# Plain fp32 products without high and low parts, row sums by two additions, and one ring of five units, in a graph layer on one core

## The chip, the cores and the metric

The kernel runs on one core of one Trainium2 chip. The metric is the time of the kernel on the device in microseconds (us). PE is the matrix engine, DVE the vector engine, ACT the scalar engine, POOL the general one, and SP issues most of the loads and stores.

## What is computed

`x` is 8192 x 128, `adj` (A below) 8192 x 8192, both fp32. The reference, cut to what matters:

```python
h = jnp.maximum(_layernorm(x, axis=-1), 0.0)
def _lap_mul(A, x):
    d = 1.0 / jnp.sqrt(jnp.sum(A, axis=-1))
    return d[:, None] * (A @ (d[:, None] * x))
z = _lap_mul(A, x) @ W1 + b1            # x here is h
z = jax.nn.leaky_relu(z, negative_slope=0.1)
sq = jnp.sum(z * z, axis=-1)
d2 = sq[:, None] + sq[None, :] - 2.0 * (z @ z.T)
S = jnp.exp(-jnp.sqrt(jnp.maximum(d2, 0.0) + 1e-10) / 2.0)
S = jnp.where(ranks < 4, S, 0.0)        # the 4 largest of each row
A2 = S + A
out = _lap_mul(A2, x) @ W2 + b2
return x + out
```

So `adj` (256 MB) is needed twice: for the first product with its row sums, and, after the similarities are known, for the second, since the degrees change.

## The kernel before

The engines are programmed by hand, each with its own instruction stream and with semaphores between them, so the order of work is the order in which the code issues it. `adj` is cut into 16 x 16 units (R, c) of 1 MB: 512 rows of the matrix (chunk R) by 512 columns, held as 128 partitions x 4 x 512. `acc` collects the 16 chunks of a product. The stages:

- **A**, every unit once, row by row R. DVE sums a unit into `part` (`sum_unit`, L787), POOL adds `part` to `rsum` (L648, `add_part`), PE turns the sums (`turn_sums`), and from them `dinv` and the scaled `h_all` of chunk R follow (`sums_root`, `root`, `scale_h`). A product (R, c) needs the scaled h of c, so in row R only units with c < R are multiplied. The units c = R to R + HOLD stay in held slots until their h is there (`held_pairs`) and are multiplied in row R + 1 or later, in one burst that starts with (R-1, R-1). The other units are dropped after their sum and loaded again in B. SP loads in the order of `ORDER`, each slot when its last user is done; at position 12 of a row it waits for `h_made` and stores h to DRAM. The products are plain fp32 here (L989).
- **B**, the dropped units again (91 of them). From here on every fp32 operand is split into a high part of type fp32r, made by ACT (`high`, L492), and a low part, made by DVE or POOL (`low`, L854 and L700). A product is three fp32r products, high x high, high x low and low x high (L1024 to L1026). Between them z is formed chunk by chunk (`Z_AT`), also with high and low parts `zTH` and `zTL`.
- **C**, 64 tiles t of 128 rows. PE makes 128 x 8192 similarities in four batches (`sim_batch`, L1082 to L1088), ACT copies them to `v` (L538), DVE finds the largest eight and their places (L928, L929). After each 8 tiles the degrees are refined (`distances`, `similarities`, `degrees`, `refine`) and a block of h is scaled and stored to `hs_dram`. From tile 16 on, each batch is followed by a quarter of a second-pass unit pair (`c_pair`). Sixteen more of these follow behind the last tile.
- **D**, per chunk R the second half of the second pass (columns 32 to 63 of the 64 tiles) into `g2`, the four neighbours of each row, gathered by POOL (`fetch`, L739), scaled by ACT and summed by DVE (L954), added by PE (`add_nbrs`, L1118), then W2 (`times_w2`, L1128), the scaling (L603) and the addition of x and b2 by POOL (`with_b2` L746, `finish` L752). SP waits for `o_made` before it loads `xin` of chunk R from R = 2 on (L439), and the chunk's units stand behind that in its queue.

Of the kernel before, what the change touches and what calls it, by code (L numbers as in the profile page):

```python
# [5 lines left out]
F32 = mybir.dt.float32  # L6
# [6 lines left out]
P = 128  # L13
D = 128
# [14 lines left out]
NF = 8  # L29
HOLD = 2  # L30
# [29 lines left out]
def held_slot(R, c):  # L60
    return {0: 0, 1: 1 + R % 2, 2: 3 + R % 3}[c - R]
# [33 lines left out]
FINAL_IN = _now  # L95
# [3 lines left out]
B_ROWS = [0, 12, 1, 11, 2, 10, 3, 9, 4, 8, 5, 7, 6]  # L99
# [3 lines left out]
Z_ROWS = [13, 14, 15] + B_ROWS  # L103
Z_AT = []
for _R in Z_ROWS:
    _t = B_END[_R] + 1 if _R in B_END else 4
    Z_AT.append(max(_t, Z_AT[-1] + 3) if Z_AT else _t)
Z_STEPS = Z_AT[-1] + 5
BRING = 6
# [3 lines left out]
U0 = 2 * BLK  # L113
NCU = T - U0
N0U = C
POOL_LOWS = 12
STAGES = (NCU + N0U) // C
DRING = 8
# [16 lines left out]


def gnn_kernel(nc, x, adj, W1, b1, W2, b2, out):
    ctx = ExitStack()
    with ctx:
# [10 lines left out]
        sel = sb("sel", [P, JT, P], F32R)  # L150
        xrow = sb("xrow", [P, W], F32R)
# [3 lines left out]
        S4 = sb("S4", [P, T, TOP])  # L155
        I8 = sb("I8", [P, T, 8], U32)
        top8 = sb("top8", [P, BLK, 8])
        dist = sb("dist", [P, BLK, TOP])
        rt = sb("rt", [P, 4, BLK])
        selp = sb("selp", [P, 4, 4])  # L160
        selm = sb("selm", [P, 4])
# [3 lines left out]
        w2s = sb("w2s", [P, D])  # L165
        b2bc = sb("b2bc", [P, D])


        with ExitStack() as first:
            unit_mem = [sb(f"unit{i}", [P, JT, W], F32, first) for i in range(11)]  # L170
            h_all = sb("h_all", [P, T, D], F32, first)
            unit_mem += [sb(f"unit{i}", [P, JT, W], F32, first) for i in range(11, 14)]
            rsum = sb("rsum", [P, 2, W], F32, first)
            part = sb("part", [P, 2, W], F32, first)
            lt = sb("lt", [P, W], F32, first)
            tmpl = sb("tmpl", [P, 2 * P], F32, first)
            w1s = sb("w1s", [P, D], F32, first)

        rest = ExitStack()
        with rest:  # L180
            itemH = sb("itemH", [P, 2, 2, W], F32R, rest)
            itemL = sb("itemL", [P, 2, 2, W], F32R, rest)
            hsH = sb("hsH", [P, BLK, D], F32R, rest)
            hsL = sb("hsL", [P, BLK, D], F32R, rest)
            with ExitStack() as simspace:
                zTH = sb("zTH", [P, N], F32R, simspace)
                zTL = sb("zTL", [P, N], F32R, simspace)
                with ExitStack() as second:
                    sb("h_again", [P, T, D], F32, second)
                    bring = sb("bring", [P, BRING, 2, W], F32, second)  # L190
                    dgs = sb("dgs", [P, JT, P], F32, second)
                    drow = sb("drow", [P, W], F32, second)
                    wt = sb("wt", [P, W], F32, second)
                    zt = sb("zt", [P, W], F32, second)
                    zq = sb("zq", [P, W], F32, second)
                v = sb("v", [P, 2, N], F32, simspace)
                cring = sb("cring", [P, 2, 2, W], F32, simspace)
                hrow = sb("hrow", [P, BLK, D], F32, simspace)
            with ExitStack() as last:
                late = sb("late", [P, 2, N // 2], F32R, last)  # L200
                sb("late_free", [P, N], F32, last)
                dring = sb("dring", [P, DRING, 2, W], F32, last)
                nbr = sb("nbr", [P, NBUF, TOP, D], F32, last)
                nsum = sb("nsum", [P, NSUMS, D], F32, last)
                ot = sb("ot", [P, 2, JT, D], F32, last)
                xin = sb("xin", [P, 2, JT, D], F32, last)
        hs2H = late[:, 0].rearrange("p (t d) -> p t d", d=D)
        hs2L = late[:, 1].rearrange("p (t d) -> p t d", d=D)

        fifo = [unit_mem[i] for i in (0, 1, 2, 3, 4, 11, 12, 13)]  # L210
        held = [unit_mem[i] for i in range(5, 11)]
# [12 lines left out]
        zz = [ctx.enter_context(nc.psum_tensor(f"zz{i}", [P, 2 * W], F32)) for i in range(3)]  # L224
# [13 lines left out]
        held_loaded = [sem(f"held_loaded{i}") for i in range(6)]  # L238
# [18 lines left out]

        b_loaded = [sem(f"b_loaded{i}") for i in range(BRING)]
        h_ready = sem("h_ready")
        l_ready = sem("l_ready")  # L260
        pool_l_ready = sem("pool_l_ready")
        pair_done = sem("pair_done")
        hsh_ready = sem("hsh_ready")
        hsl_ready = sem("hsl_ready")
# [7 lines left out]
        zh_made = sem("zh_made")  # L272
        zq_made = sem("zq_made")
        zl_made = sem("zl_made")
# [7 lines left out]
        c_loaded = [sem(f"c_loaded{i}") for i in range(2)]  # L282
# [6 lines left out]
        hrow_loaded = sem("hrow_loaded")  # L289
        hrow_made = sem("hrow_made")  # L290
        hs_stored = sem("hs_stored")
        unit_added = sem("unit_added")

        d_loaded = [sem(f"d_loaded{i}") for i in range(DRING)]
        late_h = sem("late_h")
        late_l = sem("late_l")
        nbr_loaded = [sem(f"nbr_loaded{i}") for i in range(NBUF)]
        nbr_scaled = sem("nbr_scaled")
        nsum_made = sem("nsum_made")
        nsum_used = sem("nsum_used")  # L300
# [24 lines left out]
        def pair_src(R, c, k):  # L325
            return adj[R][:, c * JT + 2 * k:c * JT + 2 * k + 2, :]

        NBP = 2 * NBU
        CP = 4 * NCU
        CP0 = 4 * N0U  # L330

        def wait_low(engine, g):

            if g < NBP:
                engine.wait_ge(l_ready, g + 1)
            elif g < NBP + CP + POOL_LOWS:
                engine.wait_ge(pool_l_ready, g - NBP + 1)
            else:
                engine.wait_ge(l_ready, g + 1 - CP - POOL_LOWS)

# [3 lines left out]
        def _(sp):  # L344
            for R in range(C):
# [3 lines left out]
                for pos, c in enumerate(ORDER[R]):  # L349
# [5 lines left out]
                    dst, loaded = mem_of(R, c)  # L355
                    sp.dma_start(dst[:, :, :], adj[R][:, c * JT:(c + 1) * JT, :]).then_inc(loaded, 16)
# [6 lines left out]
            for g in range(NBP):  # L363
                R, c = B_UNITS[g // 2]
                if g < BRING:
                    if g % 2 == 0:
                        u = FINAL_IN["fifo", 5 + g // 2]
                        sp.wait_ge(summed, UNIT[u] + 1)
                        sp.wait_ge(multiplied, PRODUCT_AT[u] + 1)
                else:  # L370
                    wait_low(sp, g - BRING)
                sp.dma_start(bring[:, g % BRING], pair_src(R, c, g % 2)).then_inc(b_loaded[g % BRING], 16)

            def c_load(q):
                if q == 0:
                    sp.wait_ge(xrow_made, 1)
                    sp.wait_ge(zl_made, C)
                if q > 1:
                    wait_low(sp, NBP + q - 2)
                u, k = q // 4, q % 4  # L380
                R, b = u % C, u // C
                src = adj[R][:, b * BLK + 2 * k:b * BLK + 2 * k + 2, :]
                sp.dma_start(cring[:, q % 2], src).then_inc(c_loaded[q % 2], 16)

            hrows = [0]

            def hrow_load(src):
                hrows[0] += 1
                sp.dma_start(hrow[:, :, :], src).then_inc(hrow_loaded, 16)

            def block_cols(ap, b):
                return ap[:, b * BLK:(b + 1) * BLK]

            q = 0
            for t in range(T):
                b, j = t // BLK, t % BLK
                if b and j == 1:
                    if b == 1:
                        sp.wait_ge(xrow_made, 1)
                        sp.wait_ge(zl_made, C)  # L400
                    if t >= U0 and (b - 2) % 2 == 0:
                        sp.wait_ge(hsl_ready, NBU + (b - 2) // 2 + 1)
                    if b > 1:
                        sp.wait_ge(hs_stored, 16 * (b - 1))
                    hrow_load(block_cols(h_dram, b - 1))
                if t >= U0:
# [769 lines left out]
```

## Time and profile before

| | us |
|---|---|
| median of three runs | 3480.76 (3479.13 to 3481.41) |
| the profiled execution | 3485.67 |
| its span, first to last instruction | 3483.9 |
| PE busy | 2718.9 |
| DVE busy | 2902.9 |
| ACT busy | 1477.0 |
| POOL busy | 1489.3 |

Busy times are sums over the whole span; an engine's share in one stage can be far from its mean. The stages run from 0 to 1024 (A), 1439 (B), 1469 to 2681 (C) and 2890 to 3484 us (D).

### The profile page before, as it was taken

Reading aid. Unit: us, or ns where it says so; the run is one execution under the profiler, and the core shown is the slowest. Engines: PE = TensorE matmul, PEld = TensorE weight load, DVE = VectorE, ACT = ScalarE, POOL = GpSimd, SP = SyncE. Lnnn points to the kernel's source line nnn. Section 1 sums busy time; section 2 is a strip of 40 time slices with the busy share of each in tenths; the row PEclk is TensorE's granted clock in tenths of the full one; section 3 lists DMA queues with packets and bytes.
Section 4 is the critical chain, followed back from the end, with each engine's and each line's share of the span. In section 5 each row is a group of like instructions: output and inputs, shape, how many; then the busy total and the mean of one; then the engine's idle time right before and its main releaser. Section 6 shows DMA issues by size and latency. Waiting matters only on the chain.

```text
span 3483.9 us, 28266 instructions
## 1 busy us (share of the span) xinstructions
PE 2718.9 (78%) x10064; PEld 1722.0 (49%) x10064; DVE 2902.9 (83%) x1357; ACT 1477.0 (42%) x1813; POOL 1489.3 (43%) x1068
## 2 busy tenths in 40 slices
PE   0345568789988777788799999999999657777776
PEld 0112223334445555555577767776776335555554
DVE  9999999999977666599989989998999346666665
ACT  0000000000026666544466656665665335656665
POOL 3333333333334444200145545454545225766664
PEclk9777788899999999999899999999999899999999
DMA  8576675766747777300034434333434567777766
GB/s 334 230 321 270 264 318 216 314 281 247 316 167 227 232 223 232 97 1 0 30 110 120 116 114 115 115 115 109 115 115 123 173 205 254 293 262 269 290 244 229
DMA packets 171673, 679.98 MB, mean 195 GB/s; under 512 B 20880, under 2 KB 36624, under 8 KB 138768
## 3 DMA queue, kind: packets, MB, share of 16 engines
q1 hardware_dynamic: 162768, 661.19, 53.7%
q0 software_dynamic: 8192, 16.79, 1.4%
q8 instruction: 82, 1.34, 0.2%
q14 instruction: 55, 0.45, 0.0%
q10 hardware_dynamic: 576, 0.20, 0.0%
HBM read 665.52 MB, written 12.58 MB: 195 GB/s over the span
## 4 chain that ended last, share of the span: by engine, by line
PE 37%; DVE 31%; issue 14%; ACT 8%; DMA 5%; POOL 3%; SPq 0%; ACTq 0%; DVEq 0%; POOLq 0%
DVE part L787 15%; ACT itemH L492 6%; PE zz L1086 6%; DVE itemL L854 6%; PE zz L1087 5%; PE zz L1088 5%; DVE I L929 4%; DVE top L928 4%; DMA cring<-adj_in 3%; PE pb L1024 3%; PE pb L1026 2%; PE pb L1025 2%; PE gb L1024 2%; PE zz L1082 2%; PE gb L1026 2%
## 5 line engine op out<-in xcount | busy, mean ns | idle before, releaser
L787 DVE TENSOR_REDUCE part<-unit 128x512 f32<-128x2048 f32 x240 | 867.4, 3674 | 0.0
L989 PE MATMUL gb<-unit,h_all 128*128 128x512 f32 x1088 | 539.2, 655 | 296.7 <-DMA unit<-adj_in 190.2
L538 ACT ACTIVATE v<-zz 128x1024 f32<-128x1024 f32 x512 | 524.4, 1027 | 504.1 <-PE zz L1088 451.5
L700 POOL TENSOR_TENSOR itemL<-cring,itemH 128x1024 fp32r<-128x1024 f32 x204 | 490.0, 2403 | 467.5 <-ACT itemH L492 467.5
L928 DVE MAX8 top<-v 128x8 f32<-128x8192 f32 x64 | 556.2, 8690 | 87.6 <-ACT v L538 87.6
L648 POOL TENSOR_TENSOR rsum<-rsum,part 128x512 f32<-128x512 f32 x240 | 304.7, 1269 | 632.5 <-DVE part L787 632.5
L929 DVE FIND_INDEX8 I<-top,v 128x8 uint32<-128x8192 f32 x64 | 555.9, 8685 | 0.0
L989 PEld LDWEIGHTS gb<-unit,h_all 128*128 128x128 f32 x1088 | 225.3, 211 | 596.5 <-issue 389.8
L854 DVE TENSOR_TENSOR itemL<-dring,itemH 128x1024 fp32r<-128x1024 f32 x256 | 322.2, 1259 | 194.4 <-ACT itemH L492 194.0
L1086 PE MATMUL zz<-zTH 128*128 128x512 f32 x1024 | 439.4, 429 | 0.0
L739 POOL DMA_INDIRECT nbr<-hs_dram,I x256 | 349.8, 1366 | 179.2 <-DVE nsum L954 90.4
L1087 PE MATMUL zz<-zTL,zTH 128*128 128x512 f32 x1024 | 408.8, 399 | 0.0
L1088 PE MATMUL zz<-zTH,zTL 128*128 128x512 f32 x1024 | 407.6, 398 | 0.0
L492 ACT ACTIVATE itemH<-dring 128x1024 fp32r<-128x1024 f32 x256 | 270.8, 1058 | 228.4 <-PE zz L1026 171.6
L854 DVE TENSOR_TENSOR itemL<-bring,itemH 128x1024 fp32r<-128x1024 f32 x182 | 239.6, 1328 | 142.2 <-ACT itemH L492 137.8
L1024 PE MATMUL zz<-itemH,late 128*128 128x512 f32 x512 | 222.6, 435 | 149.3 <-DVE itemL L854 138.3
L492 ACT ACTIVATE itemH<-cring 128x1024 fp32r<-128x1024 f32 x256 | 268.8, 1051 | 127.4 <-DMA cring<-adj_in 123.9
L1024 PE MATMUL pb<-itemH,hsH 128*128 128x512 f32 x512 | 223.7, 437 | 106.5 <-DVE itemL L854 61.0
L466 ACT ACTIVATE rt<-rt 128x4 f32<-128x4 f32 (+1 forms) x40 | 8.2, 206 | 639.6 <-DVE rt L795 509.5
L492 ACT ACTIVATE itemH<-bring 128x1024 fp32r<-128x1024 f32 x182 | 192.6, 1059 | 136.6 <-PE gb L1026 136.6
L1086 PEld LDWEIGHTS zz<-zTH 128*128 128x128 f32 x1024 | 196.9, 192 | 98.7 <-issue 64.3
L686 POOL TENSOR_TENSOR hsL<-h_all,hsH 128x512 fp32r<-128x512 f32 x91 | 151.9, 1669 | 193.6 <-ACT hsH L506 193.6
(115 smaller groups left out, 3849.7 us busy)
## 6 DMA issues: line engine op xcount, KB each, us to landing
unit<-adj_in SPq DMA_DIRECT2D x256, 1024.0 KB, 11.6
cring<-adj_in SPq DMA_DIRECT2D x256, 512.0 KB, 3.6
dring<-adj_in SPq DMA_DIRECT2D x256, 512.0 KB, 7.7
bring<-adj_in SPq DMA_DIRECT2D x182, 512.0 KB, 4.3
h_all<-x_in SPq DMA_DIRECT2D x16, 256.0 KB, 9.3
h_dram<-h_all SPq DMA_DIRECT2D x16, 256.0 KB, 2.2
hrow<-h_dram SPq DMA_DIRECT2D x8, 512.0 KB, 4.6
hs_dram<-hrow SPq DMA_DIRECT2D x8, 512.0 KB, 5.0
```

Source lines behind the costliest of these rows:

```text
L492: act.activation(itemH[:, g % 2], src, ACT.Copy).then_inc(h_ready, 1)
L538: act.activation(v[:, t % 2, p * 2 * W:(p + 1) * 2 * W], zz[(8 * t + p) % 3][:, :], ACT.Copy).then_inc(v_copied, 1)
L700: pool.tensor_tensor(itemL[:, g % 2], cring[:, q % 2], itemH[:, g % 2].bitcast(F32), ALU.subtract).then_inc(pool_l_ready, 1)
L787: dve.reduce_sum(dst, src.rearrange("p j w -> p w j"), AX_X).then_inc(summed, 1)
L854: dve.tensor_tensor(itemL[:, g % 2], src, itemH[:, g % 2].bitcast(F32), ALU.subtract).then_inc(l_ready, 1)
L928: step(dve.max(top8[:, j], v[:, t % 2]))
L929: dve.max_index(I8[:, t], top8[:, j], v[:, t % 2]).then_inc(top_found, 1)
L989: ins = pe.matmul(dst[:, :], h_all[:, c * JT + jt], src[:, jt], start=jt == 0 and (alone or (R, c) == FIRST_OF[R]), stop=jt == JT - 1 and ...
L1024: pe.matmul(dst, lh[e], H, start=start and e == 0, stop=False)
L1086: pe.matmul(dst[s], zTH[:, here], chunk(zTH, c), start=False, stop=False)
L1087: pe.matmul(dst[s], zTH[:, here], chunk(zTL, c), start=False, stop=False)
L1088: ins = pe.matmul(dst[s], zTL[:, here], chunk(zTH, c), start=False, stop=True)
```

## The change

The high and low parts go, with their buffers and the steps that make them. Every product from B on, and the similarities, is now one plain fp32 product. A row sum of a unit is two additions by DVE (128 x 1024, then 128 x 512) instead of one reduction. One ring of five 1 MB buffers carries all units from A to D, where there had been eight buffers in A and smaller rings of half units behind. Ten slots hold units in A instead of six (HOLD = 3), so 78 units are left for B. The held products use four PSUM banks in turn. Second-pass units are interleaved with the last 40 tiles of C, at one unit a batch, and are summed by ACT and POOL through `ptmp`; 32 more units follow behind, and D keeps 64. `finish` and `with_b2` move from POOL to DVE.

```diff
-NF = 8
-HOLD = 2
+NF = 5
+HOLD = 3
...
+CB = 5
+T0 = T - CB * BLK
+C_UNITS = [(R, 2 * b + e) for b in range(CB + 1) for R in range(C) for e in range(2)]
+NCU = 2 * C * CB
+N0U = 2 * C
...
+RING_UNITS = FIFO + B_UNITS + C_UNITS + D_UNITS
...
+            hb = [hb[0], hb[1], zwb, zdb]
...
+            def hsb_load(b):
+                if b == 0:
+                    sp.wait_ge(sq_turned, 1)
+                if b >= HSB:
+                    sp.wait_ge(unit_done, NBU + 2 * C * (b - HSB + 1))
+                if b:
+                    sp.wait_ge(hs_stored, 16 * b)
+                sp.dma_start(hsb[:, b % HSB], block_cols(h_dram, b)).then_inc(hsb_loaded, 16)
...
-                dve.reduce_sum(dst, src.rearrange("p j w -> p w j"), AX_X).then_inc(summed, 1)
+                dve.tensor_tensor(half[:, u % 2], src[:, 0:2], src[:, 2:4], ALU.add).then_inc(summed, 1)
...
+                dve.wait_ge(summed, u + 1)
+                dve.tensor_tensor(dst, half[:, u % 2, 0], half[:, u % 2, 1], ALU.add).then_inc(part_made, 1)
...
-            def multiply(g, dst, lh, ll, start, stop):
-                pe.wait_ge(h_ready, g + 1)
-                wait_low(pe, g)
-                for e in range(2):
-                    H, L = itemH[:, g % 2, e], itemL[:, g % 2, e]
-                    pe.matmul(dst, lh[e], H, start=start and e == 0, stop=False)
-                    pe.matmul(dst, lh[e], L, start=False, stop=False)
-                    ins = pe.matmul(dst, ll[e], H, start=False, stop=stop and e == 1)
-                ins.then_inc(pair_done, 1)
+            def multiply(f, dst, hs, start, stop):
+                src, loaded, count = ring_mem(f)
+                pe.wait_ge(loaded, count)
+                for jt in range(JT):
+                    ins = pe.matmul(dst, hs[jt], src[:, jt], start=start and jt == 0, stop=stop and jt == JT - 1)
+                ins.then_inc(unit_done, 1)
...
+                for k in range(4):
+                    ins = pe.matmul(dst[k], zT[:, here], chunk(zT, 4 * n + k), start=False, stop=True)
...
             for R in range(C):
...
-                for k in range(2 * BLK):
-                    g = R * 2 * BLK + k
-                    multiply(NBP + CP + CP0 + g, g2[R % 2], [hs2H[:, 2 * k], hs2H[:, 2 * k + 1]],
-                             [hs2L[:, 2 * k], hs2L[:, 2 * k + 1]], k == 0, False)
-                    if R and k == 4:
-                        add_nbrs(R - 1)
-                    if R and k == 10:
-                        times_w2(R - 1)
+                for k in range(DU):
+                    b, e = CB + 1 + k // 2, k % 2
+                    multiply(NFA + NBU + len(C_UNITS) + R * DU + k, g2[R % 2],
+                             [hsb[:, b % HSB, e * JT + jt] for jt in range(JT)], k == 0, False)
+                if R:
+                    add_nbrs(R - 1)
+                    times_w2(R - 1)
```

On DVE, in a row of A behind the first units, the order before is this (`part` and `rsum` take the sums, `rowsum` the turned ones):

```order
L787 TENSOR_REDUCE rsum<-unit 128x512
L787 TENSOR_REDUCE part<-unit 128x512 x3
L794 COPY rowsum<-sumb 128x4
L795 RECIPROCAL rt<-rowsum 128x4
L787 TENSOR_REDUCE part<-unit 128x512 x2
```

And of the change, at the same place (`half` holds the first addition's result):

```order
L637 TENSOR_TENSOR half<-fifo 128x1024
L648 TENSOR_TENSOR part<-half 128x512
L655 COPY rowsum<-sumb 128x4
L656 RECIPROCAL rt<-rowsum 128x4
L637 TENSOR_TENSOR half<-fifo 128x1024
L648 TENSOR_TENSOR part<-half 128x512
```

Each unit's one instruction has become two; what stands between the units is the same.

On PE, in C with second-pass work, the end of one batch and the start of the next before:

```order
L1086 MATMUL zz<-zTH 128x512
L1087 MATMUL zz<-zTL,zTH 128x512
L1088 MATMUL zz<-zTH,zTL 128x512
L1024 MATMUL pb<-itemH,hsH 128x512
L1025 MATMUL pb<-itemL,hsH 128x512
L1026 MATMUL pb<-itemH,hsL 128x512
L1024 MATMUL pb<-itemH,hsH 128x512
L1025 MATMUL pb<-itemL,hsH 128x512
L1026 MATMUL pb<-itemH,hsL 128x512
L1082 MATMUL zz<-xrow,sel 128x512 x4
```

And of the change, one batch and the start of the next:

```order
L921 MATMUL zz<-xrow,sel 128x512 x4
L924 MATMUL zz<-zT 128x512 x4
L871 MATMUL pb<-fifo,hsb 128x512 x4
L921 MATMUL zz<-xrow,sel 128x512 x4
L924 MATMUL zz<-zT 128x512 x4
```

A batch had twelve products for the similarities and six for half a unit; it has four and four, and the four are a whole unit.

On SP, from the end of C into D, with what each issue waits for, the change has this (L354 is `hsb_load`, L340 the ring's loads, L382 the load of `xin`):

```order
L340 DMA fifo<-adj_in 128x2048 [waits unit_done] x4
L354 DMA hsb<-h_dram 128x1024 [waits hs_stored,unit_done]
L340 DMA fifo<-adj_in 128x2048 [waits unit_done] x17
L358 DMA hs_dram<-hsb 128x8x128 [waits hsb_made]
L340 DMA fifo<-adj_in 128x2048 [waits unit_done] x15
L382 DMA xin<-x_in 128x512 [waits top_found]
L340 DMA fifo<-adj_in 128x2048 [waits unit_done] x4
L382 DMA xin<-x_in 128x512
L340 DMA fifo<-adj_in 128x2048 [waits unit_done] x4
L382 DMA xin<-x_in 128x512 [waits o_made]
L340 DMA fifo<-adj_in 128x2048 [waits unit_done] x4
```

The loads of whole units now stand behind the load of a block of h there, and, in D, behind the same wait for `o_made` as the half units did before.

## Rows read from the trace of the kernel before

**Rows 1.** The page: busy time, share of the span and instructions of each engine.
```profile
PE 2718.9 (78%) x10064; PEld 1722.0 (49%) x10064; DVE 2902.9 (83%) x1357; ACT 1477.0 (42%) x1813; POOL 1489.3 (43%) x1068
```

**Rows 2.** Busy time by stretch: us, PE, PEld, DVE, ACT, POOL, PE clock, DMA share, GB/s.
```profile
0.00:1024.00 1024.00, 651.72 (x1449) 285.96 (x1450) 999.11 (x423) 40.12 (x86) 365.71 (x411) 0.86 0.67 274
1024.00:1439.00 415.00, 329.44 (x1182) 222.97 (x1181) 270.14 (x224) 270.66 (x329) 195.86 (x120) 0.96 0.72 223
...
1739.00:2681.00 942.00, 930.74 (x4202) 658.73 (x4203) 869.66 (x233) 591.14 (x603) 479.59 (x223) 0.99 0.40 115
...
2890.00:3484.00 594.00, 438.68 (x1792) 304.16 (x1792) 389.80 (x336) 355.38 (x574) 386.38 (x272) 0.99 0.72 263
```

**Rows 3.** PE in order of time: start us, us, what; from A and from B.
```profile
309.60 5.69 PE L989 MATMUL gb<-unit,h_all 128*128 128x512 f32 x8 [15.65 <-DMA unit<-adj_in]
...
989.49 11.75 PE L989 MATMUL gb<-unit,h_all 128*128 128x512 f32 x27
...
1332.12 0.40 PE L1024 MATMUL gb<-itemH,hsH 128*128 128x512 f32 x1
1332.35 0.40 PE L1025 MATMUL gb<-itemL,hsH 128*128 128x512 f32 x1
```

**Rows 4.** DVE and POOL in order of time, where their additions meet.
```profile
1423.24 1.28 POOL L686 TENSOR_TENSOR hsL<-h_all,hsH 128x512 fp32r<-128x512 f32 x1
1423.71 3.01 DVE L854 TENSOR_TENSOR itemL<-bring,itemH 128x1024 fp32r<-128x1024 f32 x2 [1.60 <-ACT itemH L492]
...
3466.83 1.23 DVE L854 TENSOR_TENSOR itemL<-dring,itemH 128x1024 fp32r<-128x1024 f32 x1 [0.98 <-ACT itemH L492]
...
3469.16 2.27 POOL L746 TENSOR_TENSOR xin<-xin,b2bc 128x512 f32<-128x512 f32 x1
```

**Rows 5.** Groups of instructions: busy, mean ns of one, idle time before them.
```profile
L787 DVE TENSOR_REDUCE part<-unit 128x512 f32<-128x2048 f32 x240 | 867.4, 3674 | 0.0
L648 POOL TENSOR_TENSOR rsum<-rsum,part 128x512 f32<-128x512 f32 x240 | 304.7, 1269 | 632.5 <-DVE part L787 632.5
...
L656 POOL TENSOR_TENSOR h_all<-h_all,dinv 128x512 f32<-128x512 f32 x16 | 16.6, 1039 | 1.3
L806 DVE TENSOR_TENSOR h_all<-h_all,rt 128x512 f32<-128x512 f32 x16 | 11.1, 691 | 0.5
```

**Rows 6.** Ten microseconds of A with loads outstanding; columns as in rows 2.
```profile
20.00:30.00 10.00, 0.00 (x0) 0.00 (x0) 9.93 (x6) 0.00 (x0) 3.80 (x3) 1.00 1.02 425
```

**Rows 7.** PE: the first similarity products.
```profile
1451.55 0.80 PE L1082 MATMUL zz<-xrow,sel 32*128 32x512 f32 x4
```

**Rows 8.** DVE: the first search of tiles 0 and 8.
```profile
1468.80 8.70 DVE L928 MAX8 top<-v 128x8 f32<-128x8192 f32 x1 [16.92 <-ACT v L538]
...
1608.66 8.69 DVE L928 MAX8 top<-v 128x8 f32<-128x8192 f32 x1
```

**Rows 9.** PE: the first batch behind second-pass work and the last of C.
```profile
1741.83 0.80 PE L1082 MATMUL zz<-xrow,sel 32*128 32x512 f32 x4
...
2677.72 0.51 PE L1082 MATMUL zz<-xrow,sel 32*128 32x512 f32 x4
```

**Rows 10.** D: SP's waits, gathers, the first loads of two chunks, and the last output.
```profile
SPq L439 <- POOL ot L752: 192.3, 14, 14.2
...
L739 POOL DMA_INDIRECT nbr<-hs_dram,I x256 | 349.8, 1366 | 179.2 <-DVE nsum L954 90.4 <-issue 67.8 <-DMA hs_dram<-hrow 20.1
...
2992.54 6.45 DMA dring<-adj_in
3248.88 3.90 DMA dring<-adj_in
...
3474.11 1.05 PE L1118 MATMUL zz<-ident,nsum 128*128 128x128 f32 x8
...
3478.36 1.26 POOL L752 TENSOR_TENSOR ot<-ot,xin 128x512 f32<-128x512 f32 x1 [6.92 <-ACT ot L603]
```

More of the change, by code:

```diff
@@ L164, in gnn_kernel @@
         b1col = sb("b1col", [P, 1])
-        w2s = sb("w2s", [P, D])
-        b2bc = sb("b2bc", [P, D])
         with ExitStack() as first:
-            unit_mem = [sb(f"unit{i}", [P, JT, W], F32, first) for i in range(11)]
-            h_all = sb("h_all", [P, T, D], F32, first)
-            unit_mem += [sb(f"unit{i}", [P, JT, W], F32, first) for i in range(11, 14)]
+            held = [sb(f"held{i}", [P, JT, W], F32, first) for i in range((HOLD + 1) * (HOLD + 2) // 2)]
             rsum = sb("rsum", [P, 2, W], F32, first)
             part = sb("part", [P, 2, W], F32, first)
+            half = sb("half", [P, 2, 2, W], F32, first)
             lt = sb("lt", [P, W], F32, first)
@@ L177, in gnn_kernel @@
             w1s = sb("w1s", [P, D], F32, first)
[L179 to L206, printed above, removed]
@@ L237, in gnn_kernel @@
         fifo_loaded = [sem(f"fifo_loaded{i}") for i in range(NF)]
-        held_loaded = [sem(f"held_loaded{i}") for i in range(6)]
+        held_loaded = [sem(f"held_loaded{i}") for i in range((HOLD + 1) * (HOLD + 2) // 2)]
         summed = sem("summed")
@@ L256, in gnn_kernel @@
         act_step = sem("act_step")
[L258 to L264, printed above, removed]
+        unit_done = sem("unit_done")
         group_added = sem("group_added")
@@ L361, in _, with ring_load @@
                         sp.dma_start(tiles(h_dram, R), tiles(h_all, R)).then_inc(h_stored[R % 2], 16)
[L363 to L368, printed above, removed]
+            def ring_load(f):
+                before = f - NF
+                if before < NFA:
+                    u = FIFO[before]
+                    sp.wait_ge(summed, UNIT[u] + 1)
+                    if u in PRODUCT_AT:
@@ L385, in _ @@
[L385 to L394, printed above, removed]
+                    sp.wait_ge(unit_done, before - NFA + 1)
+                dst, loaded, _ = ring_mem(f)
+                sp.dma_start(dst[:, :, :], unit_src(*RING_UNITS[f])).then_inc(loaded, 16)
+            f = NFA
+            for n in range(NBU):
+                ring_load(f)
+                f += 1
@@ L969, in _, with finish @@
+            def finish(R):
+                dve.wait_ge(o_scaled, R + 1)
+                dve.wait_ge(xin_made, R + 1)
+                og = ot[:, R % 2]
+                dve.tensor_tensor(og, og, xin[:, R % 2], ALU.add).then_inc(o_made, 1)
+            dve.wait_ge(small_loaded, 64)
+            for R in range(C):
+                for r in range(JT):
+                    sum_nbr(R * JT + r)
+                    if R and r == 0:
                         add_chunk(R - 1)
+                    if r == 1:
+                        with_b2(R)
+                    if R and r == 2:
+                        finish(R - 1)
```

528 lines of the change are left out of this document (189 added, 339 removed).

## The prediction

> **What bounds the kernel now.** I read the page first, then the stretches of the five stages, then the chain of work that ended last, then single engines in order of time. The page's busy times say that no engine is full over the whole span [rows 1], so each stage is read by itself [rows 2]. In stage A DVE is busy 999 of 1024 us: it makes one row sum per unit with an instruction of 3.67 us, sixteen a row, and the chain runs through it. Stage B takes 415 us for 91 units with PE, DVE and ACT each only partly busy: they hand each other high and low parts. In C the first sixteen tiles go at DVE's pace (its two searches, 8.7 us each), and the other 48 at PE's: 931 of 942 us busy. In D no engine is full; the chain there is a loop through PE, ACT, POOL, SP and a load, once per chunk.
>
> **Price of a product.** In A the old kernel already has plain fp32 products. Each is two records; 27 records follow each other in 11.75 us, 0.43 us apart at the full clock [rows 3]. So one 128x512 fp32 product costs 0.857 us and a unit of four 3.43 us. The fp32r ones start 0.23 us apart [rows 3], three of them 0.69 us. The plain product is thus 0.17 us dearer on PE than the three that it replaces; what it saves is ACT's, DVE's and POOL's splitting. Right after PE was idle a unit costs more: its 8 records took 5.69 us [rows 3], and others of 5.7 to 6.6 stand in the same stretch, so I add 2.8 us for a cold start.
>
> **Stage A.** Per unit DVE now does a 128x1024 add with two inputs in SBUF, which costs 1.23 us [rows 4], and a 128x512 one, 0.69 us [rows 5]: 1.92 instead of 3.67 us. Alone that would be 31 us a row, plus 6 us for the normalisation and the held additions.
> But POOL adds `part` to `rsum` once per unit (1.27 us [rows 5]), and the reduction, which reads one tensor, never met it. Two additions did [rows 4]: DVE's pair at 1423.71 took 3.01 us where 2 x 1.23 = 2.46 is its price, so it began 0.55 us late, at 1424.26, which is 1.02 us after POOL's subtraction had begun; and POOL's addition at 3469.16 took 2.27 instead of 1.27 us because a DVE addition was running. So they take turns, and the turn of a POOL addition is 1.02 us. A unit costs 1.23 + 0.69 + 1.02 and small gaps, 3.0 us.
> The Trainium skill, "SBUF — State Buffer", section "Who interferes with whom", says that a VectorE instruction with two SBUF inputs contends with a GpSimd one that reads SBUF, and that the second waits for the whole of the first; the trace agrees on the contention. By whole instructions, 1.27 in place of 1.02 us, thirteen rows would be about 49 us longer in all, and the kernel would come out near 3494 us.
> A row is then 16 x 3.0 = 48, plus 6 for DVE's other work, less 3 that runs under it, plus 3 for POOL's two multiplications by a row vector (1.04 us each [rows 5]) and its small steps: 54 us. Two waits add to this. SP may load the first of four held units (position 12) only when PE has multiplied the third held pair of the same row, because that slot is reused. The burst of products starts when h of the row before is scaled, at about 22 us of the row (five units at 3.0, normalisation, POOL's turns), and the four units take 13.7 + 2.8 us: 38.5. The load lands 5.5 us later, at 44, when DVE wants it at 42. Then SP waits for h of this row (`h_made`) before position 13. I take 3 us for both: 57 us. Late rows are PE's: R + 4 units at 3.43 and 1.2 us for turning the sums: 59.5, 62.9 and 66.4 us for rows 13 to 15. Sum: first load 6.7, two rows of 54, eleven of 57, 188.8 for the last three, and 18 for the last scaling and four units: 948 us, where it was 1024. Bounds: without any contention a row is set by the burst, 38 less 4 us to the load, 5.5, four more loads at 2.5 (425 GB/s [rows 6]) and x and h: 50 us, PE from row 11 on, A = 872. If every small step of POOL waits for a DVE addition, 65 us a row, A about 1055.
>
> **Stage B to the first similarity.** 78 units instead of 91 (HOLD = 3), 267.5 us, and 15 x 2 + 14 small 512-column products of 0.857, 38 us. Loads need 2.5 us a unit and hide, because the ring runs on from A. The tail (last group added, z, squares, transposes) was 12.5 us from 1439 to 1451.55 [rows 7] and stays. 318 us, where it was 428.
>
> **Stage C.** The first tile's sixteen products start cold; DVE begins 20 us after PE (17.3 before [rows 7, 8]). Eight tiles took 139.9 us on DVE [rows 8], 17.49 each. PE needs 4 x (4 x 0.857 + 0.7) = 16.5 us for a tile of similarities alone (0.7 is what an old batch has beside its products), so DVE still sets the pace of 24 tiles (T0 = 24). PE runs ahead by its buffers and is through tile 23 at 22 x 17.49 + 11 = 396 us after DVE's start. Then come 160 batches of similarities with one unit each. The old ones took (2677.72 - 1741.83) / 190 = 4.93 us [rows 9], eighteen fp32r products in it (4.16). With eight fp32 ones (6.86) it is 7.6 us, so 1216 us. From the first similarity product to the last that is 20 + 396 + 1216 - 3.4 = 1628.6 us, with 160 of the 256 units of the second pass done; it was 1229 us with 96 of them. PE is the bound here and its work grows, so this is where the change pays.
>
> **The 32 units behind C.** SP has `hsb_load(7)` ahead of their loads, and it waits until all 160 units are done; so nothing is prefetched, and PE idles about 6.5 us (0.5 MB and 1 MB). DVE needs 17.4 us for the last tile and some 6 us of distances, table loads and degrees before it can free the first sum, about 1 us later than PE wants. Then 28 units at 3.43. D begins 122 us after the last similarity.
>
> **Stage D.** PE's share is 4 units a chunk, 13.7 us. POOL issues 16 gathers a chunk at 1.37 + 0.30 us, 26.7 us, and less when DVE adds little (0.94 us is its shortest), so 20 to 27. Neither sets the pace. SP waits for `o_made` of chunk R-2 before the x tile of chunk R, and chunk R's units stand behind it in its queue. Before, SP spent 192 us in fourteen such waits [rows 10]. PE takes the sums of chunk R-1 behind the units of R, so the loop is: output of R-2 ready, 0.41 us to the issue; first load (3.9 to 6.45 us for 0.5 MB [rows 10], mean of fourteen 4.64, plus 1.23 for the other half) 5.87; four units from cold, 16.5; neighbour sums, DVE, W2, ACT, 4.25 from 3474.11 to 3478.36 [rows 10]; DVE's last addition 0.72. That is 27.75 us; it was 36.8. The work that POOL's gathers hide under is this loop; if it were shorter they would be the bound at 21 us. Chunks 0 and 1 are not gated, 27.4 us; then 5, fourteen loops of 27.75, and 10.2 for the last output: 431 us, where it was 594.
>
> **Sum.** 948 + 318 + 1628.6 + 122 + 431 = 3448 us of span, against 3483.9. The profiled execution took 1.8 us more than its span and lay 4.9 over the median of the three shown, so I forecast 3445 us in those terms.
>
> **Rivals.** (1) No contention in A: rows of 50 us, A = 872, total 3369. For it: two long streams of additions never meet in this trace. Against it: the delayed instructions of [rows 4]. (2) The turns cost more: a POOL addition holds DVE for its whole record, 1.27 us (rows of 61 us, 3494 in all), or POOL's ten small steps a row each wait for a DVE addition, and through two `part` buffers DVE stands still meanwhile. From rows of 59.5 us on (32 us over thirteen rows) the kernel is no longer faster; at 63 to 65 it is 3525 to 3550, slower. (3) PE's clock stays at 1.2 GHz through D, since PE idles some 8 us a loop: units cost 27.4 instead of 16.5 us, fourteen times, 3445 + 153 = 3598, slower. Against it: bursts in A behind longer idle times reached 2.4 GHz within their second unit. (4) The loop through `o_made` hides behind loads that come early, and POOL's gathers set D at 21 to 23 us: some 85 us less, 3360. Against it: the order of SP's queue.
>
> **Chances.** Forecast 0.50, its own range 3405 to 3485; rival 1 0.15; rival 2 0.20; rival 3 0.05; rival 4 0.10. Range for 8 in 10: 3360 to 3530. What a measurement tells from no change is 0.2%, 7 us. Faster: 0.25 from rivals 1 and 4 and most of the forecast, 0.67 in all; same 0.08; slower 0.25.
>
> **What would show it.** Adds of `half` near 1.23 us alone and up to 2.3 us where POOL adds, rows of A 57 us apart up to row 12 and growing after; fp32 products 0.43 us a record; loaded tiles 30.4 us apart at a clock of 0.99; in D one wait of SP for `o_made` a chunk and chunks 27.75 us apart. The prediction is wrong if `half` is never delayed, or if PE in D starts its units without waiting for a load.

## The result

The changed kernel takes 3402.46 us (median of 4 runs, 3399.12 to 3404.26), the kernel before 3479.95 us (4 runs, 3478.92 to 3481.41). The ratio is 0.9776, 95% interval 0.9759 to 0.9793: faster by 77.5 us, where 35 were forecast. The page of the changed kernel, busy times; against it stand [rows 1]:

```profile
PE 2975.7 (87%) x7652; PEld 1287.2 (38%) x7652; DVE 1957.4 (58%) x1179; ACT 750.6 (22%) x1084; POOL 880.7 (26%) x785
```

DVE is 946 us less busy, ACT 726, and PE 257 more, yet only 82 us of span are gone. The stretches of the changed kernel show where, against [rows 2]: A, B, C to the first second-pass unit, C from there, and D (columns as in [rows 2]).

```profile
0.00:900.40 900.40, 669.42 (x1553) 298.58 (x1554) 713.36 (x681) 37.17 (x82) 514.46 (x410) 0.91 0.79 314
900.40:1219.90 319.50, 311.24 (x726) 137.15 (x724) 34.49 (x57) 32.25 (x50) 15.58 (x15) 0.99 0.70 240
1219.90:1642.00 422.10, 397.82 (x1165) 158.90 (x1165) 401.66 (x84) 200.66 (x202) 5.40 (x10) 1.00 0.05 19
1642.00:2835.00 1193.00, 1193.00 (x3182) 500.81 (x3181) 704.35 (x156) 380.74 (x423) 93.16 (x88) 1.00 0.41 141
...
2956.70:3401.60 444.90, 288.90 (x769) 141.10 (x767) 74.58 (x177) 89.80 (x304) 232.86 (x240) 0.81 0.53 196
```

| part | forecast, us | measured, us |
|---|---|---|
| A | 948 | 900.4 |
| B to the first similarity | 318 | 319.5 |
| first to last similarity | 1628.6 | 1614.9 |
| the 32 units behind C | 122 | 121.9 |
| D | 431 | 444.9 |

Four parts are within 3.3%. A is 48 us shorter than forecast and is as large as the whole miss; the smaller misses of C and D cancel.

**A.** A row is counted from DVE's first write of its `rsum` (the second addition of its first unit). That starts at 112.24 in row 2 and at 694.14 in row 13: eleven rows in 581.9 us, 52.9 each, where 57 were forecast. The groups of the changed kernel that answer to [rows 5] (busy, mean ns | idle before):

```profile
L637 DVE TENSOR_TENSOR half<-fifo 128x1024 f32<-128x1024 f32 x198 | 283.7, 1433 | 50.4 <-DMA fifo<-adj_in 49.8
L648 DVE TENSOR_TENSOR part<-half 128x512 f32<-128x512 f32 x240 | 264.4, 1102 | 34.9 <-POOL rsum L549 9.7 <-DVE half L637 0.9
L637 DVE TENSOR_TENSOR half<-held 128x1024 f32<-128x1024 f32 x58 | 92.7, 1598 | 72.1 <-DMA held<-adj_in 72.1
...
L549 POOL TENSOR_TENSOR rsum<-rsum,part 128x512 f32<-128x512 f32 x240 | 410.7, 1711 | 351.5 <-DVE part L648 348.4 <-POOL rsum L549 0.4
```

DVE and POOL do meet, which is called a collision here: undisturbed, the two additions of a unit are 1.21 and 0.69 us, their means are 1.43 to 1.60 and 1.10, and POOL's addition has gone from 1.27 to 1.71. DVE also waits for loads, 122 us in all. One unit with a collision, DVE and POOL in order of time (start us, us):

```profile
448.78 1.21 DVE L637 TENSOR_TENSOR half<-fifo 128x1024 f32<-128x1024 f32 x1
448.94 2.18 POOL L549 TENSOR_TENSOR rsum<-rsum,part 128x512 f32<-128x512 f32 x1 [0.63 <-DVE part L648]
450.10 1.57 DVE L648 TENSOR_TENSOR part<-half 128x512 f32<-128x512 f32 x1
451.59 0.67 DVE L672 TENSOR_REDUCE rt<-lt 128x4 f32<-128x512 f32 x1
```

POOL's addition comes while `half` is being written and takes 0.91 us more than its own 1.27; then `part` takes 0.88 us more than its own 0.69. From `half` to the next DVE instruction it is 451.59 - 448.78 = 2.81 us, not 3.0. Not every unit is like this one: in the same row units without a collision take 1.9 us, and one in which `half` is delayed too takes 3.66.

**C.** Second-pass batches on PE, in order of time, against [rows 3, 9]:

```profile
1642.07 3.60 PE L871 MATMUL pb<-fifo,hsb 128*128 128x512 f32 x8
1645.60 0.50 PE L921 MATMUL zz<-xrow,sel 32*128 32x512 f32 x4
1646.03 3.70 PE L924 MATMUL zz<-zT 128*128 128x512 f32 x8
1649.57 3.60 PE L871 MATMUL pb<-fifo,hsb 128*128 128x512 f32 x8
```

A batch is 7.50 us from unit to unit (forecast 7.6), PE without a gap.

**D.** SP's issues of two chunks, what PE does with the second, and D's longest waits:

```profile
3163.24 0.33 SPq L382 DMA_DIRECT2D xin<-x_in  x1
...
3191.69 0.33 SPq L382 DMA_DIRECT2D xin<-x_in  x1
3192.06 1.91 SPq L340 DMA_DIRECT2D fifo<-adj_in  x4
```
```profile
3197.44 15.40 PE L871 MATMUL zz<-fifo,hsb 128*128 128x512 f32 x32 [9.57 <-DMA fifo<-adj_in]
3212.68 1.05 PE L954 MATMUL zz<-ident,nsum 128*128 128x128 f32 x8
3214.52 1.16 PE L964 MATMUL zz<-w2s,acc 128*128 128x128 f32 x8 [0.78 <-DVE acc L794]
```
```profile
SPq L382 <- DVE ot L805: 155.6, 6, 26.7
PE zz L871 <- DMA fifo<-adj_in: 58.0, 6, 9.8
```

And what stands between PE's neighbour sums and the output `ot`, ACT's scaling first, then DVE:

```profile
3215.71 1.14 ACT L507 ACTIVATE ot<-zz,dinv 128x128 f32<-128x128 f32 x4 [16.82 <-PE zz L964]
3218.04 0.42 DVE L783 TENSOR_TENSOR nhalf<-nbr 128x256 f32<-128x256 f32 x1 [2.25 <-ACT nbr L498]
3218.57 0.29 DVE L788 TENSOR_TENSOR nsum<-nhalf 128x128 f32<-128x128 f32 x1
3218.78 0.69 DVE L805 TENSOR_TENSOR ot<-ot,xin 128x512 f32<-128x512 f32 x1
```

The loop through `o_made` is there: SP waits for the output of the chunk before the last (six waits, 155.6 us, between 3163 and 3331), and PE waits for the loads queued behind it. `ot` is added at 3104.66 and, six chunks later, at 3276.38: 28.6 us a chunk; over all fourteen loops, 2990.18 to 3392.43, it is 28.7. The last view shows a wait inside the loop that the change put there: `finish` is now on DVE and stands behind the third neighbour sum of the next chunk. ACT has scaled the output at 3216.85, but DVE idles 2.25 us for the scaled neighbours of that sum and adds `ot` 1.93 us after ACT was done.

### The profile page after: what moved, and what is told of

The parts are those of the page before. It is cut to its first block, busy times and chain, and to the rows that moved or that the text cites. A ratio compares the mean times of both kernels' runs of the same rounds, so it can differ in the third digit from the quotient of the medians.

```text
span 3401.6 us, 20742 instructions
## 1 busy us (share of the span) xinstructions
PE 2975.7 (87%) x7652; PEld 1287.2 (38%) x7652; DVE 1957.4 (58%) x1179; ACT 750.6 (22%) x1084; POOL 880.7 (26%) x785
## 4 chain that ended last, share of the span: by engine, by line
PE 68%; DVE 19%; DMA 6%; issue 3%; POOL 2%; ACT 1%; SPq 1%; DVEq 0%; ACTq 0%; POOLq 0%
PE pb L871 19%; PE zz L924 18%; PE gb L837 8%; PE gb L871 8%; PE zz L871 7%; DVE I L766 6%; DVE top L765 6%; DMA fifo<-adj_in 5%; DVE half L637 4%; PE zz L921 2%; PE hb L837 1%; DVE part L648 1%; DMA held<-adj_in 1%; POOL rsum L549 1%; PE zwb L837 1%
## 5 line engine op out<-in xcount | busy, mean ns | idle before, releaser
L924 PE MATMUL zz<-zT 128*128 128x512 f32 x2048 | 949.0, 606 | 0.0
L456 ACT ACTIVATE v<-zz 128x1024 f32<-128x1024 f32 x512 | 522.0, 1024 | 1037.0 <-PE zz L924 975.6
L871 PE MATMUL pb<-fifo,hsb 128*128 128x512 f32 x1536 | 687.5, 594 | 6.4 <-DMA fifo<-adj_in 6.4
L837 PE MATMUL gb<-fifo,h_all 128*128 128x512 f32 x960 | 446.0, 623 | 129.1 <-DMA fifo<-adj_in 129.1
L924 PEld LDWEIGHTS zz<-zT 128*128 128x128 f32 x2048 | 368.6, 190 | 431.6 <-issue 431.6
L871 PEld LDWEIGHTS pb<-fifo,hsb 128*128 128x128 f32 x1536 | 292.5, 191 | 375.2 <-issue 375.2
L871 PE MATMUL zz<-fifo,hsb 128*128 128x512 f32 x512 | 254.7, 661 | 135.5 <-DMA fifo<-adj_in 135.5
L837 PEld LDWEIGHTS gb<-fifo,h_all 128*128 128x128 f32 x960 | 189.7, 200 | 374.0 <-issue 231.3
L637 DVE TENSOR_TENSOR half<-fifo 128x1024 f32<-128x1024 f32 x198 | 283.7, 1433 | 50.4 <-DMA fifo<-adj_in 49.8
L648 DVE TENSOR_TENSOR part<-half 128x512 f32<-128x512 f32 x240 | 264.4, 1102 | 34.9 <-POOL rsum L549 9.7
L871 PE MATMUL gb<-fifo,h_all 128*128 128x512 f32 x624 | 272.7, 592 | 0.0
L871 PEld LDWEIGHTS gb<-fifo,h_all 128*128 128x128 f32 x624 | 118.6, 190 | 149.2 <-issue 149.2
L921 PE MATMUL zz<-xrow,sel 32*128 32x512 f32 x1024 | 130.1, 497 | 24.3 <-ACT v L456 24.3
L637 DVE TENSOR_TENSOR half<-held 128x1024 f32<-128x1024 f32 x58 | 92.7, 1598 | 72.1 <-DMA held<-adj_in 72.1
```

The source lines that it names most:

```text
L456: act.activation(v[:, t % 2, p * 2 * W:(p + 1) * 2 * W], zz[(8 * t + p) % 3][:, :], ACT.Copy).then_inc(v_copied, 1)
L637: dve.tensor_tensor(half[:, u % 2], src[:, 0:2], src[:, 2:4], ALU.add).then_inc(summed, 1)
L648: dve.tensor_tensor(dst, half[:, u % 2, 0], half[:, u % 2, 1], ALU.add).then_inc(part_made, 1)
L837: ins = pe.matmul(dst[:, :], h_all[:, c * JT + jt], src[:, jt], start=jt == 0 and (alone or (R, c) == FIRST_OF[R]), stop=jt == JT - 1 and ...
L871: ins = pe.matmul(dst, hs[jt], src[:, jt], start=start and jt == 0, stop=stop and jt == JT - 1)
L921: pe.matmul(dst[k], sel[rows, n, :], xrow[rows, :], start=True, stop=False)
```

## Experiments

All edits are to the changed kernel. A is counted to the first record of B's products.

### The reduction back

```diff
-                dve.tensor_tensor(half[:, u % 2], src[:, 0:2], src[:, 2:4], ALU.add).then_inc(summed, 1)
...
-                dve.tensor_tensor(dst, half[:, u % 2, 0], half[:, u % 2, 1], ALU.add).then_inc(part_made, 1)
+                dve.reduce_sum(dst, src.rearrange("p j w -> p w j"), AX_X).then_inc(summed, 1)
```

> Edit: the row sum of a unit is again one reduction over the four blocks of the unit instead of two additions; all else as in the changed kernel. Theory on record (VectorE sets the rows of the first stage; the two additions save VectorE the difference): the reduction took 3.28 us a unit in the kernel before, the two additions take 1.43 + 1.10 = 2.53 us here with GpSimd's turns in them, so a row of 16 units grows by 16 x 0.75 = 12 us less what of it falls into the load waits (7.6 us a row): rows of 58 to 64 us, the first stage 980 to 1030 us, the whole 80 to 130 us longer than the changed kernel. Rival (the shorter rows come from the load order and the larger store of held units, not from VectorE): rows stay within 3 us of 52.3 us and the whole within 40 us.

Measured 3538.03 us, ratio to before 1.016 (1.0143 to 1.0177); rows of 60 to 63.6 us, A 1033.8. It is 136 us longer than the changed kernel, more than expected, because the price written into the expectation (3.28 us) was too low: the trace has 3.67 [rows 5], and 3.67 here:

```profile
L644 DVE TENSOR_REDUCE part<-fifo 128x512 f32<-128x2048 f32 x159 | 575.5, 3671 | 0.0
```

With the reduction in it, the kernel with all other parts of the change is 1.6% slower than before. So in this kernel the gain hangs on the two additions; what they would give in the kernel before, alone, was not tried.

### POOL's additions left out

```diff
-                pool.tensor_tensor(rsum[:, R % 2], rsum[:, R % 2], part[:, a % 2], ALU.add).then_inc(part_added, 1)
+                if pos == 1:
+                    pool.tensor_scalar(rsum[:, R % 2], rsum[:, R % 2], 0.05, None, ALU.add).then_inc(part_added, 1)
+                else:
+                    pool.nop().then_inc(part_added, 1)
```

> Edit: GpSimd leaves out 15 of the 16 additions of a unit's part to the row's sum and keeps one cheap operation on it, so the sums are not the reference's; loads, waits and all else stay. Theory (GpSimd's turn costs VectorE about 0.9 us in units where they meet, 163 us over the stage): the half and part operations fall to their shortest, 1.21 and 0.69 us in all units, 1.93 us a unit, VectorE needs 31 + 6 = 37 us a row, and what is left is the wait for loads: rows of 44 to 50 us, first stage 770 to 850 us. Rival (no contention, loads alone set the 52.3 us of a row): VectorE's waits grow by what its operations lose, and rows stay at 50 to 53 us.

One run, 3351.28 us; A 845.8, rows of 44 to 46.4 us up to row 4 and 47.3 to 52.8 up to row 11. Row 9, by DVE's groups:

```profile
L640 DVE TENSOR_TENSOR half<-fifo 128x1024 f32<-128x1024 f32 x12 | 14.8, 1231 | 3.6 <-DMA fifo<-adj_in 3.5
L651 DVE TENSOR_TENSOR part<-half 128x512 f32<-128x512 f32 x15 | 11.0, 735 | 1.6
L640 DVE TENSOR_TENSOR half<-held 128x1024 f32<-128x1024 f32 x4 | 4.9, 1221 | 9.0 <-DMA held<-adj_in 9.0
```

The delays are gone, so POOL's additions were their cause. DVE's three groups of additions, 641 us in the changed kernel, sum to 488 here. Of these 153 us only 55 come back as time in A: DVE's idle time before loads grows from 122 to 224 us in their place (122.2 and 101.8 here, 49.8 and 72.1 in the changed kernel).

### DVE does the third addition itself

```diff
+                if pos:
+                    dve.wait_ge(part_made, u + 1)
+                    dve.tensor_tensor(rsum[:, R % 2], rsum[:, R % 2], dst, ALU.add).then_inc(part_added, 1)
...
-                pool.tensor_tensor(rsum[:, R % 2], rsum[:, R % 2], part[:, a % 2], ALU.add).then_inc(part_added, 1)
+                pool.wait_ge(part_added, a + 1)
```

> Edit: VectorE does the third addition of a unit, part to the row's sum, itself; GpSimd only waits for it. Theory (the turn of GpSimd costs VectorE about as much as the addition itself would): a unit is 1.21 + 0.69 + 0.6 to 0.7 = 2.5 to 2.6 us without meeting GpSimd, a row is 41 + 6 us and up to 7 us of waits for loads: rows of 48 to 52 us, first stage 830 to 895 us, the whole 5 to 70 us shorter than the changed kernel. Rival (contention is small, so the moved work is added on top): rows of 56 to 62 us and the whole 60 to 130 us longer.

Measured 3385.50 us, ratio 0.9724 (0.9708 to 0.9741); A 882.3, rows 48.8 to 52.9 up to row 11. A unit on DVE:

```profile
481.70 1.22 DVE L635 TENSOR_TENSOR half<-fifo 128x1024 f32<-128x1024 f32 x1
483.02 0.69 DVE L646 TENSOR_TENSOR part<-half 128x512 f32<-128x512 f32 x1
483.75 0.69 DVE L649 TENSOR_TENSOR rsum<-rsum,part 128x512 f32<-128x512 f32 x1
484.36 1.22 DVE L635 TENSOR_TENSOR half<-fifo 128x1024 f32<-128x1024 f32 x1
```

484.36 - 481.70 = 2.66 us a unit, against 2.81 with POOL's help. The help costs DVE more than the work it takes over, and the kernel is 17 us shorter, within the expected 5 to 70.

### Similarities by three fp32r products

```diff
-                    ins = pe.matmul(dst[k], zT[:, here], chunk(zT, 4 * n + k), start=False, stop=True)
+                    pe.matmul(dst[k], zT[:, here], chunk(zT, 4 * n + k), start=False, stop=False)
+                    pe.matmul(dst[k], zT[:, here], chunk(zT, 4 * n + k), start=False, stop=False)
+                    ins = pe.matmul(dst[k], zT[:, here], chunk(zT, 4 * n + k), start=False, stop=True)
```

> Edit: each fp32 product of the similarities is replaced by three products in fp32r of the same operands, so the similarities are three times too large and less exact; the instructions before the change had this number. Theory (in the similarity stage TensorE is the bound, and one fp32 product costs 0.857 us against 3 x 0.23 = 0.69 us for the three): 160 batches of 4 products each lose 4 x 0.167 = 0.67 us, 107 us in all, the stretch from the first to the last similarity falls from 1615 to about 1508 us, and the first stage stays as it is. Rival (the batches are bound by VectorE's maxima or by evictions): the stretch changes by less than 30 us.

One run, 3299.43 us, 103 less; first to last similarity product 1506 us, 108 less, A the same (902.1). PE in the middle of C:

```profile
2000.03 0.39 PE L925 MATMUL zz<-zT 128*128 128x512 f32 x1
2000.26 0.39 PE L926 MATMUL zz<-zT 128*128 128x512 f32 x1
2000.49 0.40 PE L924 MATMUL zz<-zT 128*128 128x512 f32 x1
```

The fp32r products are 0.23 us apart, and 108 us over 640 products are 0.169 us each: the price difference of 0.167 us is confirmed, and C pays it in full.

### Two entries of SP's queue in A, moved alone and together

Held loads ascending, and the store of h later:

```diff
-    held = [c for c in range(R + HOLD, R - 1, -1) if c < C]
+    held = [c for c in range(R, R + HOLD + 1) if c < C]
```
```diff
-                    if pos == 12:
+                    if pos == 15:
                         sp.wait_ge(h_made, R + 1)
```

> Edit: the held units of a row are loaded in ascending order of their chunk instead of descending. Theory: VectorE's wait of 3.6 us a row at position 12, where the held load waits on SyncE for TensorE's product of the third held pair, goes away because that pair's load no longer stands behind it: rows with held loads 2.5 to 4 us shorter, the whole 25 to 45 us shorter. Rival (the wait is one of transfer rate and moves to the next load): rows within 1 us of 52.3 us, the whole within 12 us.

Measured 3402.23 us, ratio 0.9764 (0.9748 to 0.9780): nothing gained, A 901.0. That is the number of the rival; the rows below show why.

> Edit: the store of h, and with it SyncE's wait for ScalarE's h, is issued at position 15 of a row instead of position 12. Theory: VectorE's wait of 3.3 us a row at position 13 behind that wait goes away: the whole 20 to 40 us shorter. Rival (the transfers alone are late, the wait in SyncE's queue costs nothing): the whole within 12 us.

Measured 3382.57 us, ratio 0.9703 (0.9687 to 0.9719): 19.9 us less, at the lower edge of the expected 20 to 40; A 880.6. The long idle times of DVE in row 8 (in the brackets) show what happens: first in the changed kernel, then with held loads ascending, then with the later store.

```profile
465.14 1.34 DVE L637 TENSOR_TENSOR half<-held 128x1024 f32<-128x1024 f32 x1 [2.42 <-DMA held<-adj_in]
...
470.46 1.22 DVE L637 TENSOR_TENSOR half<-held 128x1024 f32<-128x1024 f32 x1 [2.30 <-DMA held<-adj_in]
```
```profile
467.42 0.69 DVE L648 TENSOR_TENSOR part<-half 128x512 f32<-128x512 f32 x1 [2.43 <-POOL rsum L549]
...
472.18 1.23 DVE L637 TENSOR_TENSOR half<-held 128x1024 f32<-128x1024 f32 x1 [4.07 <-DMA held<-adj_in]
```
```profile
449.95 1.23 DVE L637 TENSOR_TENSOR half<-held 128x1024 f32<-128x1024 f32 x1 [3.98 <-DMA held<-adj_in]
...
452.41 1.99 DVE L637 TENSOR_TENSOR half<-held 128x1024 f32<-128x1024 f32 x1 [0.43 <-DMA held<-adj_in]
```

The two waits stand in series in SP's queue. With the first gone DVE comes sooner to the second, behind `h_made`, and waits 4.07 us there instead of 2.30; another 2.43 go to POOL, whose additions stand behind its scaling of h. With only the second gone the first grows, to 3.98 us in this row. Over all of A DVE idles before held loads for 72.1 us in the changed kernel, 57.6 with held loads ascending and 39.6 with the later store.

### The x tiles behind the units in D

```diff
+                for k in range(DU):
+                    ring_load(f)
+                    f += 1
                 if R == 0:
                     sp.wait_ge(top_found, T)
                 if R > 1:
                     sp.wait_ge(o_made, R - 1)
                 sp.dma_start(xin[:, R % 2], tiles(x, R)).then_inc(xin_loaded[R % 2], 16)
-                for k in range(DU):
-                    ring_load(f)
-                    f += 1
```

> Edit: in the last stage the load of a chunk's x tiles, with its wait for the output of the chunk before the last, stands in SyncE's queue behind the chunk's ring loads instead of ahead of them. Theory (a loop: the output made on VectorE releases that load, the ring loads behind it are late, TensorE waits 9.9 us a chunk for them): the last stage's chunk falls from 28 us to the next bound, GpSimd's 16 gathers at about 1.3 us or TensorE's units, 20 to 22 us, over 13 chunks 75 to 105 us shorter in all. Rival (the gathers or TensorE's products already set 28 us a chunk): the whole within 15 us.

Measured 3277.63 us, ratio 0.9403 (0.9386 to 0.9420): 125 us less, more than expected. D alone:

```profile
2955.70:3277.20 321.50, 268.52 (x769) 137.98 (x767) 75.81 (x177) 93.15 (x304) 231.35 (x240) 0.92 0.74 272
```

321.5 instead of 444.9 us, 20.1 a chunk. From 3000 to 3250 POOL waits for no other engine and no load, but for 0.3 us ("issue" is time in which it waited for nothing that the profile shows):

```profile
POOL nbr L614 <- issue: 60.0, 197, 0.3
POOL nbr L614 <- DVE nsum L788: 0.3, 1, 0.3
```

So POOL's gathers are the next bound, 16 x (0.96 + 0.30) = 20.2 us a chunk. The prediction's fourth rival named this bound, at 21 to 23 us; the loop had hidden it.

### All three orders

> Edit: the three orders together: held loads ascending, the store of h at position 15, x tiles loaded behind the ring loads. Theory: the three gains add, 50 to 80 us in the first stage and 75 to 105 us in the last: 3400 - 125 to 185, so 3215 to 3275 us. Rival (the first stage's waits take each other's place): only the last stage's gain is left, 3300 to 3325 us.

Measured 3256.02 us, ratio 0.9335 (0.9316 to 0.9354). The total lies in the expected 3215 to 3275, but by luck: A gives 24 us (876.6), not 50 to 80, and D gives 124 (321.4), not 75 to 105. Behind the later store the ascending order takes A only from 880.6 to 876.6. Rows 5 to 10 are 50.4 us each. Row 8, DVE's groups:

```profile
L648 DVE TENSOR_TENSOR part<-half 128x512 f32<-128x512 f32 x15 | 17.4, 1160 | 3.9 <-POOL rsum L549 2.4
L637 DVE TENSOR_TENSOR half<-fifo 128x1024 f32<-128x1024 f32 x12 | 17.1, 1428 | 0.0
L637 DVE TENSOR_TENSOR half<-held 128x1024 f32<-128x1024 f32 x4 | 7.3, 1832 | 0.0
```

DVE waits for no load here, so neither the loads nor their order set this row; the next run shows that DVE's and POOL's additions do.

### The same with DVE's own third addition

> Edit: the three orders together (held loads ascending, store of h at position 15, x tiles behind the ring loads), and VectorE does the third addition of a unit itself. In the run of the three orders alone rows of the first stage were 50.4 us with VectorE never waiting for a load: 16 units of 2.81 us and 5.4 us. Theory (VectorE's turns set those rows): with 0.69 us for its own addition a unit is 1.22 + 0.69 + 0.69 + small gaps = 2.65 us, a row 42.4 + 5.4 = 48 us, and the whole is 20 to 35 us shorter than with the three orders alone, 3221 to 3236 us. Rival (TensorE's product units, or the loads, already set 50 us a row from row 6 on, since rows without GpSimd's additions were 50.4 us too): early rows 2 to 3 us shorter, later ones the same, the whole within 12 us of 3256 us.

Measured 3223.37 us (5 runs), ratio 0.9265 (0.9253 to 0.9278): the fastest, 179 us below the changed kernel and 33 below the run before, all of it in A (843.8), as expected. Rows 4 to 11 are 47.8 us but for one of 48.1. PE is busy 92% of its span:

```profile
PE 2951.3 (92%) x7652; PEld 1280.1 (40%) x7652; DVE 1969.4 (61%) x1419; ACT 753.9 (23%) x1084; POOL 500.2 (16%) x545
```

> Edit: as the run before, but with the held units loaded in descending order as in the changed kernel. Theory (descending order keeps a held load behind TensorE's product of the third held pair): VectorE waits 2 to 3 us a row for it, rows of 50 to 51 us, 15 to 30 us longer than with ascending order. Rival (the first wait is hidden once the store is later): within 10 us of it.

Measured 3238.41 us, ratio 0.9305 (0.9291 to 0.9320); A 858.7: 15 us longer, at the lower edge of the expected 15 to 30. The ascending order is worth nothing alone, 4 us of A behind the later store while POOL adds, and 15 us once DVE makes all its additions itself as well.

### Two held columns

```diff
-HOLD = 3
+HOLD = 2
```

> Edit: the changed kernel with two held columns instead of three (six held units in use; the memory stays as it is), so 13 products move from the first stage into the second. Theory (in rows 0 to 11 of the first stage VectorE, not TensorE, sets the length, and one product less per row buys only what the loads waited for): the second stage up to the first similarity grows by 13 x 3.43 = 45 us from 319 to 364 us; the first stage loses 3.4 us in each of its last three or four rows and 0 to 2 us in the others, 10 to 35 us; the whole is 10 to 35 us longer. Rival (the burst of held products sets all rows of the first stage): rows 3 us shorter throughout, first stage 850 us, the whole within 10 us.

Measured 3434.78 us, ratio 0.9876 (0.9861 to 0.9891), 32 us longer. First product of B to first similarity 364.4 us, A 885.8, rows 0 to 10 still 51.7 to 54 us. The product moved out of these rows saves nothing there; the 14.5 us by which A is shorter are in its last rows, and B pays 45. So the larger store is worth 32 us.

## Why the prediction was wrong

**Direction, stages and most prices held.** The kernel became faster. The time is inside the range for 8 in 10 (3360 to 3530), 2.5 us below the forecast's own range of 3405 to 3485. B and the 32 units behind C came to within 2 us. But the gain is 77.5 us where 35 were forecast.

**The step that failed is the row of A: "54 us. Two waits add to this ... 57 us".** Eleven rows were 45.1 us shorter in all than 11 x 57, and the two rows forecast at 54 took 52.1 and 51.7, 4.2 less. The late rows, PE's, came together as counted: from row 13 to the end of A 206.3 us, forecast 188.8 + 18 = 206.8. (The first row starts at 8.43, where the forecast had the first load at 6.7: the first `half` lies between.) By terms:

- *16 units at 3.0 us, 48, and 6 less 3 plus 3 for the other work: 54.* The row without load waits took 50.4 us, 3.6 less. At 2.81 us a unit, that of the one shown above, 45.0 are the units and 5.4 the rest; since units differ (1.9 to 3.7 us), only the sum of the two is measured. The turn itself was read well: in that unit POOL can begin when `half` ends, at 449.99, and `part`, with 0.69 us of its own, begins at 450.98, 0.99 us later (forecast 1.02). But the gap of 0.11 us that lies between two dependent DVE instructions anyway runs under this turn, and I added gaps on top; and the next record starts 0.08 us before `part` ends. That makes 0.2 us a unit.
- *Two waits, 3 us.* They are there, where they were said to be, and longer (2.42 and 2.30 us in row 8). But the changed kernel's row 8 is 52.1 us against 50.4 without them: their 4.7 us cost 1.7. Over all eleven rows, with the last already PE's, it is 52.9 - 50.4 = 2.5. Waits and collisions stand in for each other, as the run without POOL's additions shows from the other side, where 153 us of collisions less bring 102 us of waits more. That POOL gets its additions done while DVE waits is the likely way; it was not tried by itself.

That collisions cause the delays is shown by leaving POOL's additions out, and again by the unit of 2.66 us when DVE adds alone; that the row without load waits is 50.4 us, by the three orders. How the 0.2 us of a unit come about is read from one unit's records.

**Rival 1 (no contention) is excluded** by the 153 us of longer additions. **Rival 2 (a turn of a whole record, 1.27 us, or small steps that wait as well) did not come either:** it needs rows of 59.5 us and more, and rows 0 to 11 took 51.7 to 53.6. In the unit shown, if both instructions keep their own lengths, `part` began at 450.98, 0.14 us before the end of POOL's record, and DVE lost 0.88 us, not 1.27. The Trainium skill, "SBUF — State Buffer", section "Who interferes with whom", calls the port pair that VectorE and GpSimd share "an exclusive lock". The trace agrees nearly, with the 0.14 us between.

**C.** 160 batches of 7.50 instead of 7.6 us are 16 us less, and the stretch before them took 2 us more: the 14 us. **D.** The path of the loop was right, but one wait on it was put at nothing. A loop took 28.7 us instead of 27.75, over fourteen loops the 14 us. From the neighbour sums to the start of `ot` it was 3218.78 - 3212.68 = 6.1 us, where the term, read from the kernel before, had 4.25: there POOL made the last addition, and here it stands on DVE behind a neighbour sum of the next chunk (the 1.93 us above). The load and the cold units were 0.4 us shorter each than their terms. **Rival 3** (clock at 1.2 GHz throughout D) did not come: the granted clock, as a share of 2.4 GHz, was 0.81 there, and four units took 15.4 to 17.0 us, not 27.4. **Rival 4** did not come in this kernel, but was the bound behind the loop.

Misses of single terms partly cancel: -48 in A, -14 in C, +14 in D, +1.5 in B.

## What to carry to other kernels

When two engines take turns at a memory, price the turn by the start-to-start time of a whole unit of work and not by adding durations and gaps: gaps run under turns, and waits for loads and collisions stand in for each other. Of two waits in series in one DMA queue, here the removal of one gave nothing and that of the other 20 us, and what each is worth changed with the rest, so try them alone and together. When work moves to another engine, look at what it will queue behind there. Look in each stage for a load that waits for an output and has other loads queued behind it: here that order was worth 125 us, more than the whole change.

## What was not expected of the hardware

- Handing a third addition to POOL makes the unit longer (2.81 us) than DVE doing all three (2.66 us).
- Gathers on POOL took 0.97 us each where they had taken 1.37 [rows 10], with no edit to them. DVE adds less in this stage than it did; that this is the cause was not tried.
- In D the granted PE clock was 0.81 with PE idle near 10 us a chunk, and 0.92 once the loop was cut; 769 records kept PE busy for 288.9 us before the cut and as many for 268.5 after it.
